# Step loop of a graph layer: TensorE loads its waited counts without run-time assertions

**Profile.** One profiled execution on the slowest core, in us unless ns is written; L12 is line 12 of the kernel. 1 busy time (PEld: TensorE's weight loads), 2 busy tenths in 40 slices (PEclk: granted clock), 3 DMA queues, 4 the chain that ended last, 5 costly groups with the idle time before them and its releaser, 6 DMA issues.

```text
span 3499.6 us, 45116 instructions
## 1 busy us (share of the span) xinstructions
PE 1775.1 (51%) x9272; PEld 1497.0 (43%) x9273; DVE 1821.3 (52%) x7586; ACT 974.3 (28%) x2606; POOL 2088.5 (60%) x1834
## 2 busy tenths in 40 slices
PE   7403343433345666566666666666666666664000
PEld 2102333333344545455555555555555555553000
DVE  9994222222227999844444444444444444443996
ACT  8980011111124555511111111111111111111333
POOL 0005776443305555377777777777777777777442
PEclk9755666666667777776666666666666777666555
DMA  1392343232214555333333333333333333334785
GB/s 57 140 389 85 121 129 117 99 102 85 99 48 178 192 190 194 140 65 60 60 60 59 58 59 59 60 59 60 60 59 59 60 59 60 59 60 105 277 320 212
DMA packets 224957, 386.25 MB, mean 110 GB/s; under 512 B 35400, under 2 KB 137148, under 8 KB 224908
## 3 DMA queue, kind: packets, MB, share of 16 engines
q0 software_dynamic: 94080, 102.86, 16.6%
q1 hardware_dynamic: 95656, 180.38, 15.2%
q10 hardware_dynamic: 35172, 102.51, 7.4%
HBM read 231.48 MB, written 154.13 MB: 110 GB/s over the span
## 4 chain that ended last, share of the span: by engine, by line
POOL 38%; issue 27%; DVE 19%; PE 6%; DMA 5%; ACT 2%; DVEq 1%; POOLq 0%; ACTq 0%; SPq 0%
POOL osum L473 16%; POOL got_a L459 10%; POOL got_b L459 8%; PE acc L635 5%; POOL dense L488 4%; DVE stats L1293 2%; DMA osum<-total,give 2%; DVE stats L1214 2%; DMA dense<-y_dram,list_i 2%; DVE dense L1001 2%; DVE dense L1246 2%; DVE dense L1206 1%; ACT dense L865 1%; DVE dense L1002 1%; DVE tmp L1169 1%
## 5 line engine op out<-in xcount | busy, mean ns | idle before, releaser
L488 POOL DMA_INDIRECT dense<-y_dram,list_i x392 | 371.3, 947 | 572.7 <-DVE list_i L1103 285.7
L473 POOL DMA_INDIRECT osum<-total,give x392 | 622.0, 1587 | 126.4 <-issue 118.6
L689 PE MATMUL bank<-w_sb,in_t 128*128 128x128 f32 x2352 | 487.3, 398 | 165.3 <-ACT in_t L833 165.3
L689 PEld LDWEIGHTS bank<-w_sb,in_t 128*128 128x128 f32 x2352 | 466.1, 307 | 204.0 <-ACT in_t L833 157.2
L635 PE MATMUL acc<-dense,got_a 128*128 x1568 | 298.8, 377 | 461.3 <-issue 327.6
L635 PEld LDWEIGHTS acc<-dense,got_a 128*128 128x128 f32 x1568 | 288.5, 288 | 472.1 <-issue 472.1
L1119 DVE TENSOR_SCALAR got_a<-iota_h,dense 128x128 f32<-128x128 f16 x784 | 174.2, 294 | 571.5 <-PE acc L635 570.5
L459 POOL DMA_INDIRECT got_a<-x_dram,take_a x392 | 376.7, 961 | 143.1 <-issue 114.6
L459 POOL DMA_INDIRECT got_b<-x_dram,take_b x392 | 372.2, 950 | 119.5 <-issue 119.2
L1274 DVE RECIPROCAL rstd<-dev 128x4 f32<-128x4 f32 x98 | 17.4, 178 | 728.4 <-ACT dev L840 728.4
L673 PE MATMUL bank<-ident,got_a 128*128 128x128 f32 x392 | 140.0, 367 | 469.8 <-DMA got_b<-x_dram,take_b 468.9
(11 more groups left out here) (194 smaller groups left out, 3589.3 us busy)
## 6 DMA issues: line engine op xcount, KB each, us to landing
dense<-in_x SPq DMA_DIRECT2D x96, 512.0 KB, 6.5
osum<-zeros SPq DMA_DIRECT2D x49, 512.0 KB
agg<-dense ACTq DMA_DIRECT2D x98, 256.0 KB, 2.1
ea<-in_edge_attr SPq DMA_DIRECT2D x97, 256.0 KB, 3.0
y_dram<-dense ACTq DMA_DIRECT2D x48, 512.0 KB, 8.4
dense<-agg SPq DMA_DIRECT2D x48, 512.0 KB, 5.3
x_dram<-dense ACTq DMA_DIRECT2D x48, 512.0 KB, 5.5
dense<-x_dram SPq DMA_DIRECT2D x48, 512.0 KB, 5.4
```

The source lines that it names most:

```text
L473: nc.gpsimd.indirect_dma_start(table, bass.IndirectOffsetOnAxis(give[g][:, k:k + 1], 0), total[g][:, k, :], None, bounds_check=None, oob_i ...
L488: nc.gpsimd.indirect_dma_start(ring[:, i % RING * D:(i % RING + 1) * D], None, y_dram, bass.IndirectOffsetOnAxis(list_i[:, i:i + 1], 0), b ...
L689: nc.tensor.matmul(bank[7][:, k, :], in_t[w][:, k, :], w1_sb[:, w, :], start=k == 0 and w == 0, stop=False, skip_group_check=True)
```

**Starting point.**

| | us |
|---|---|
| time, median of 3 runs | 3503.7 (3503.26 to 3504.14) |
| profiled execution's own time | 3501.36 |
| its span | 3499.6 |
| step loop, first to last multiplication (L635) | 305.3 to 1061.6 |

**Task.**

```python
def _L0_gnn_ref(x, edge_index, W, b):
    n = x.shape[0]
    loop = jnp.arange(n, dtype=edge_index.dtype)
    src = jnp.concatenate([edge_index[0], loop])
    dst = jnp.concatenate([edge_index[1], loop])
    xw = x @ W
    deg = jax.ops.segment_sum(ones, dst, num_segments=n)
    dinv = jnp.where(deg > 0, jax.lax.rsqrt(deg), 0.0)
    msg = xw[src] * (dinv[src] * dinv[dst])[:, None]
    return jax.nn.relu(jax.ops.segment_sum(msg, dst, num_segments=n) + b)

edge_index = jnp.stack([src, dst])
x = _layernorm(x + _L0_gnn_ref(x, edge_index, L0_gnn_W, L0_gnn_b), axis=-1)
x = _layernorm(x + _L1_gnn_ref(x, edge_index, edge_attr_128, ...), axis=-1)
```

**Change tried.** The helper `values` takes the lower bound as an argument, and the load of the four counts is given a reason for which the run-time bounds check is left out, as the two loads of offsets had already. The values, their bounds and the waits on them stay.

```diff
-            def values(table, high, why=None):
+            def values(table, low, high, why):
 
                 return nc.values_load_multi_w_load_instructions(
-                    table, engines=[mybir.EngineType.PE], min_val=0 if why else 1, max_val=high,
+                    table, engines=[mybir.EngineType.PE], min_val=low, max_val=high,
                     skip_runtime_bounds_check_because=why)[1]
 
             with pe.Fori(0, steps // HOT_RING) as i:
-                of = values(off_tab[0:1, 0, bass.ds(i * HOT_RING, HOT_RING)], (RING - 1) * D,
+                of = values(off_tab[0:1, 0, bass.ds(i * HOT_RING, HOT_RING)], 0, (RING - 1) * D,
                             "slot numbers masked with the ring's size")
-                to = values(off_tab[0:1, 1, bass.ds(i * HOT_RING, HOT_RING)], (ACC_BANKS * HALF - 1) * D,
+                to = values(off_tab[0:1, 1, bass.ds(i * HOT_RING, HOT_RING)], 0, (ACC_BANKS * HALF - 1) * D,
                             "slot numbers masked with the accumulators' number")
-                until = values(wait_tab[0:1, bass.ds(i * HOT_RING // 4, HOT_RING // 4)], tiles)
+                until = values(wait_tab[0:1, bass.ds(i * HOT_RING // 4, HOT_RING // 4)], 1, tiles,
+                               "counts of one and more, kept as unsigned 16 bits")
```

**After the run.** Faster: a run takes 1.4% less time than it did.

The time fell from 3503.9 us to 3455.9 us (medians of four runs each; 3451.55 to 3459.39 after), a ratio of 0.9862 with a 95% interval of 0.9844 to 0.9879: 48.0 us less. The profiled execution after took 3459.39 us with a span of 3457.6 us. The busy time of TensorE and GpSimd is within 0.2% of before; what changed is idle time. The page counts 44,724 instructions instead of 45,116: 392 fewer, eight in each of the 49 turns.

What follows compares the result with a forecast made beforehand. The prediction took TensorE's sequencer to bound 43 of 49 step-loop turns and gathers about six. Removing 1.1 us from each of the 43 gives 47 us, from 3503.9 us to a predicted 3457 us, range 3449 to 3471 us.

Steps and rivals of the forecast that it cites:

- The assertions lie on the path, about 1.1 us a turn: Step loop, between the count load's end and the last assertion (609.3 to 610.4 us): about 1.1 us of every turn.
- All of this is serial on the sequencer: Gap before a turn's first multiplication: table loads, then four assertions with fused register operations, run serially on TensorE's sequencer.
- About six early turns, bound by gathers, give nothing: Start of the step loop: GpSimd's gathers, one every 1.24 us, up to 20 us a turn, bind about six turns.
- The forecast for the rest, 43 x 1.1 = 47 us: Step loop's turns counted as bound by the sequencer: 43, each giving 1.1 us, together 47 us.
- Waits put down to SyncE's queue were only last events: Later turns of the step loop: waits put down to SyncE set no length, since these turns last as long as others.
- The strongest way to the other side: Step loop: early waits end with tiles landing, count-load latency remains; time near 3500 us, within 0.2%; chance of same 0.05.
- The stages behind start earlier with the same work: Stages after the step loop: they simply start earlier, their work unchanged; no separate size given.

**Why the prediction was right.**

The prediction was 3457 us (3449 to 3471); the kernel takes 3455.9 us. The main cause of the gain: in the step loop TensorE waits each turn for its own sequencer, which loads the turn's table values one after the other before the first step, and ahead of each of the last 43 of 49 turns four assertions with their register operations added 1.14 us to this, at 0.285 us each. So the last turn started 49.1 us earlier, and the time fell by 48.0 us.

- **The assertions lie on the path, about 1.1 us a turn.** Right. It was read off the gap between the end of the count load (609.3 us) and the last assertion (610.4 us). After the change the semaphore wait follows the load at once, and a turn shortened from 15.42 to 14.28 us. The assertions show as 18 ns pieces of the sequencer, under no engine's busy time, and yet move the end. The Trainium skill, in "Perfetto Trace Analysis", section "Sequencer Loop", states that a sequencer pushes an engine instruction into a queue, while it starts executing a control instruction in its microcode. The trace agrees: the removed assertions are records of the sequencer alone.
- **All of this is serial on the sequencer, so what goes is their time.** Right. With a second unasserted load of 0.99 us in their place, a turn grew by 0.99 us and the time went back to 3500.6 us. With 16 assertions put into the changed kernel, on other values, a turn grew by 4.50 us, 0.281 us for each. With the asserted load moved to the head of the turn, where TensorE is still multiplying, 0.93 of the 1.14 us stayed (15.21 us a turn), so most of their cost did not come from standing where TensorE is idle. The 0.21 us that the move saved (11 us of the kernel's time) is not explained by fixed durations: the same table loads took 9.64 us together instead of 9.86 us.
- **About six early turns, bound by gathers, give nothing.** Right: the sixth turn starts at 392.92 us before and at 392.81 us after, so the assertions ahead of the first six turns gave nothing; the five turns between last some 16 to 20 us in both kernels. From the first to the sixth start GpSimd issued 70 gathers in 88 us, one every 1.25 us, and with those 16 assertions a turn these five turns grew by 1.4 us each and not by the 4.50 us of the later ones. So in the changed kernel the sequencer did not bind them; that the gathers did is read from the traces, since no run made the gathers cheaper. The forecast for the rest, 43 x 1.1 = 47 us, stands against 43 x 1.139 = 49.0 us from the start of the sixth turn to that of the last; the small rest is the price, rounded down to 1.1 us.
- **Waits put down to SyncE's queue were only last events.** Right: from the seventh turn to the thirteenth the kernel before spends 15.46 us a turn (408.59 to 501.36 us), with each of these turns put down to that queue; the same six turns shortened to 14.30 us (406.85 to 492.64 us) when the assertions went. Had landing tiles set their length, taking the assertions out would not have shortened them.
- **The strongest way to the other side was a latency of the loaded values, which a bare wait would have to sit out too.** It did not happen: the wait is at 609.2 us, just as the load ends.
- **The stages behind start earlier with the same work.** Right by the medians. Between the profiled executions 4 to 7 us of the loop's gain are missing at later points; the two profiled executions lie 3.5 us above and 2.6 us below their medians, and no cause was looked for.

**What to carry to other kernels.**

Where an engine's idle time is put down to issue, list the sequencer's own instructions in that gap: register operations, assertions, loads of registers and semaphore waits are not counted as busy, but here they took up 10 to 11 us of a turn of 14 to 15 us, and at the head of a turn each was worth about its own time wherever the sequencer set the turn's length. Moving them under running multiplications gave back only 0.21 of 1.14 us; taking them out gave all of it. Price a removal by the distance from the instruction ahead to the one behind (0.285 us for an assertion here), not by the duration of the piece that carries the name (18 ns), and count only the turns that this sequencer, and not the engine's data, holds up. A wait's named releaser is a weak sign; compare the length of turns with and without that name.

**What the runs showed of the hardware.**

- An assertion's recorded 18 ns is a small part of its cost of 0.281 to 0.285 us; most is the fused register operation ahead of it (146 ns) and the gaps between.
- Loading registers from a table costs by the register: four took 0.987 us and sixteen 3.787 us in the kernel before (the shortest loads of sixteen took 3.78 us in every run), so 2.80 / 12 = 0.233 us for each further one. The Trainium skill, in "Runtime: NRT & Kernel Launch", section "Instruction fetch mechanics", gives some 200 ns per register, even in bulk, and speaks of register loads that the runtime puts in. Here the kernel loads from its own tables in on-chip memory, and the measured price is a little higher.
- These loads are not of fixed length. The first load of offsets in a turn took 4.95 us on average between 600 and 920 us in the kernel before, against 3.92 us for the second load, of the same size. With the count load put first, that one grew from 0.99 to 1.21 us and the first offset load shrank to 4.64 us. The first load starts while the multiplications of the turn before still run, but that alone does not lengthen it: in one turn of that run the count load ran under them from 612.9 us in an undisturbed 0.984 us, and the offset load that started at 615.2 us, as they ended (615.26 us), took 5.05 us. The cause is open.
